# Second attention: landmark scores, their maximum and subtraction behind the sixth of eight steps of the key scores

## Chip, cores and metric

One core of one Trainium2 chip. The metric is the device time of one execution in microseconds; the median of three runs of the kernel before is 2214.03 us (2209.29 to 2220.62).

## What is computed

The reference is one transformer stretch on 4 x 1024 tokens of width 256: a linear attention, a mixture of experts (16 experts, top 2, capacity 640), a second attention and the same mixture once more, each with a layer norm ahead and added to its input. The change touches the second attention, per batch and head (16 heads of width 16, 64 landmarks):

```python
q_l = q.reshape(b, h, m, l, dh).mean(axis=3)      # 64 landmarks: means of 16 tokens
k_l = k.reshape(b, h, m, l, dh).mean(axis=3)
sim1 = jnp.einsum('bhid,bhjd->bhij', q, k_l)      # token rows
sim2 = jnp.einsum('bhid,bhjd->bhij', q_l, k_l)    # landmark scores, 64 x 64
sim3 = jnp.einsum('bhid,bhjd->bhij', q_l, k)      # key scores, 64 x 1024
attn1, attn2, attn3 = (jax.nn.softmax(s, axis=-1) for s in (sim1, sim2, sim3))
attn2_inv = _moore_penrose_pinv(attn2, 6)         # six iterations of matmuls
out = attn1 @ (attn2_inv @ (attn3 @ v))
```

## The kernel before

The program runs four blocks one after the other: linear attention, experts (names with f_), second attention (`nystrom_attention`, line 1066, names with n_), experts again (g_). All instructions are laid out without loops on the chip. Each engine has its own list of instructions and goes through it in order; semaphores, raised by the instruction that makes a thing and awaited by the one that uses it, tie the lists together. The order is written by hand in `batches` (line 1172), which every engine calls with its own four functions: `project` (layer norm, q, k, v of a tile of 128 tokens), `pairs` (landmarks and keys), `inverse` (the pseudo-inverse) and `rows` (token rows, output, routing logits). So one line of `batches` sets the place of a stage on all engines at once.

For each of the four batches `body` runs `pairs` with "open" (queries masked by head parity, `q_par`), then eight steps 0 to 7 (`PR` = 8) of key scores with the last three tiles of the previous batch's `rows` between the first of them, then "landmarks", then eight token steps, "close", the inverse and the rows.

- A step on TensorE (lines 1439 to 1451) writes two PSUM banks with two matmuls of 32 rows each, over 512 keys. Even steps use banks 0 and 1, odd steps banks 2 and 3. From step 2 on it waits until VectorE has taken the maximum of the step two before (`s3_chain`). Steps 0, 1, 4 and 5 use the row groups 0 and 1 of the array (partitions 0 to 63), steps 2, 3, 6 and 7 the groups 2 and 3.
- A step on VectorE (line 1649) takes the maximum over both banks into `max3`.
- "landmarks" on TensorE (lines 1420 to 1433): waits for rows of the previous batch, eight matmuls of 32 rows over 64 columns into banks 4 to 7 (`s2_psum`), two in each row group; then, when the combined maximum `mx` (`mx_ready`) and the subtraction (`s2_shifted`) are there, the transpose of `mx` into bank 5, whose landmark scores the subtraction has read by then.
- "landmarks" on VectorE (lines 1650 to 1661): the combined maximum `mx` of all eight steps (line 1653), then the maximum of the landmark scores (line 1657) and their subtraction into `s2` (line 1659).
- "landmarks" on ScalarE (lines 1325 to 1331): the exponential of `s2`, then the copy of the transposed maximum to `mT`.
- A token step computes the scores of 128 keys turned round (line 1474), subtracts `mT` by a further group of matmuls (line 1481), takes the exponential on ScalarE (`e3T`, line 1343) and multiplies by `v` (line 1489). The first token step stands right behind the transpose. "close" copies the sums (`b3s`, line 1337) on the way to the inverse.

In the trace an fp32 matmul is two records, and `max3`, `max2` and `s2` appear as n_max and n_s, as buffer numbers are left out.

Of the kernel before, what the change touches and what calls it, by code (L numbers as in the profile page):

```python
# [60 lines left out]
def at_least(eng, sem, count):  # L61

    if isinstance(count, int) and count <= 0:
        return
    eng.wait_ge(sem, count)
# [1000 lines left out]
def nystrom_attention(nc, core, wqkT, wvT, woT, bqk, bv, bo, rwT, rb):  # L1066
# [13 lines left out]
    PR = 8  # L1080
    ITERS = 6
    SIM1, SIM2, SIM3 = 1.0 / 64, 1.0 / 1024, 1.0 / 64
    with ExitStack() as stack:
# [76 lines left out]
        def first(b):  # L1160
            return isinstance(b, int) and b == 0
# [3 lines left out]
        def stages(slot, project, b):  # L1165

            for lag, stage in ((2, "normalise"), (3, "transpose"), (5, "v"), (4, "qk"), (1, "stats"), (6, "sums")):
                t, odd = divmod(slot - lag, 2)
                if not odd and 0 <= t < BT:
                    project(b, t, stage)  # L1170

        def batches(eng, project, pairs, inverse, rows):

            def tail(b, step):
                if not first(b + 1):
                    rows(b, BT + step)

            def body(b, more):  # L1180
                pairs(b, "open")
                tail(b - 1, 0)
                if eng is nc.tensor:
                    pairs(b, 0)
                    tail(b - 1, 1)
                else:

                    tail(b - 1, 1)
                    pairs(b, 0)
                pairs(b, 1)  # L1190
                tail(b - 1, 2)
                for step in range(2, PR):
                    pairs(b, step)
                pairs(b, "landmarks")
                for t in range(BT):
                    pairs(b, ("tokens", t))
                    if more and t >= BT - 2:
                        stages(t - BT + 2, project, b + 1)
                pairs(b, ("tokens", BT))
                pairs(b, "close")  # L1200
                if more:
                    stages(2, project, b + 1)
                for slot in range(3 * ITERS + 1):

                    for group in range(2):
                        inverse(b, (slot + 2) // 3 - 1, (slot + 2) % 3, group)
                    if more:
                        stages(slot + 3, project, b + 1)
                for step in range(BT):
                    rows(b, step)  # L1210

            for slot in range(SLOTS):
                stages(slot, project, 0)
            body(0, True)
            for b in range(1, NB - 1):
                body(b, True)
            body(NB - 1, False)
            for step in range(3):
                tail(NB - 1, step)

        with nc.Block() as block:
# [80 lines left out]
            def _(act):  # L1302
# [21 lines left out]
                def pairs(b, step):  # L1324
                    if step == "landmarks":
                        act.wait_ge(S["s2_shifted"], b + 1)
                        act.activation(s2[:, :, :], s2[:, :, :], ACT.Exp, scale=SIM2).then_inc(S["e2_ready"], 1)

                        act.wait_ge(S["mT_psum"], b + 1)
                        at_least(act, S["sT_psum"], 4 * BT * b)  # L1330
                        act.activation(mT[:, :], bank[5][:, 0:P], ACT.Copy).then_inc(S["mT_ready"], 1)
                    if step == ("tokens", 4) and not first(b):
                        routing.exponentials(act, b - 1)
                    if step == "close":
                        act.wait_ge(S["b3_psum"], 2 * (BT * b + BT))
                        at_least(act, S["b3T_psum"], b)
                        act.activation(b3s[0:33, :], bank[6][0:33, :], ACT.Copy).then_inc(S["b3_kept"], 1)
                    if isinstance(step, tuple) and step[1] < BT:
                        t = step[1]
                        act.wait_ge(S["sT_psum"], 4 * (BT * b + t + 1))  # L1340

                        at_least(act, S["b3_psum"], 2 * (BT * b + t - 1))
                        act.activation(e3T[:, t % 2, :, :, :].rearrange("p k r c -> p r k c"),
                                       psum[:, 0:4, 0:256].rearrange("p r (k c) -> p r k c", k=KD), ACT.Exp, scale=SIM3).then_inc(S["e3_ready"], 1)
# [18 lines left out]
                def rows(b, step):  # L1363
# [19 lines left out]
                    if 0 <= step - 3 < BT:  # L1383
# [3 lines left out]
                        act.activation(xrT[:, :, :], bank[6][:, 0:256].rearrange("p (k t) -> p k t", k=KD), ACT.Copy).then_inc(S["xrT_ready"], 1)  # L1387

                batches(act, project, pairs, inverse, rows)
                routing.exponentials(act, NB - 1)  # L1390

            @block.tensor
            def _(pe):
# [25 lines left out]
                def pairs(b, step):  # L1419
                    if step == "landmarks":  # L1420

                        at_least(pe, S["o_ready"], BT * b)
                        at_least(pe, S["x_chain"], 4 * BT * b - 3)
                        at_least(pe, S["logits_read"], BT * b)
                        for k in range(KD):
                            for r in range(4):
                                rows32 = slice(32 * r, 32 * r + 32)
                                ins = pe.matmul(bank[4 + r][:, 64 * k:64 * k + 64], q_par[rows32, k, :, :], k_sum[rows32, k, :], start=True, stop=True)
                                ins.then_inc(S["s2_psum"], 1)

                        pe.wait_ge(S["mx_ready"], b + 1)
                        pe.wait_ge(S["s2_shifted"], b + 1)
                        pe.transpose(bank[5][:, 0:P], mx[:, :], ident).then_inc(S["mT_psum"], 1)
# [146 lines left out]
                def row_logits(i):  # L1580
# [3 lines left out]
                    ins.then_inc(S["logits_psum"], 1)  # L1584

                batches(pe, project, pairs, inverse, rows)
                routing.count(pe, NB - 1, bank[7])

            @block.vector
            def _(dve):  # L1590
# [47 lines left out]
                def pairs(b, step):  # L1638
# [7 lines left out]
                    if isinstance(step, int):  # L1646
                        pr, c = step // 2 * 2, step % 2
                        dve.wait_ge(S["s3_psum"], 2 * (PR * b + step + 1))
                        dve.tensor_reduce(max3[:, c, pr:pr + 2], psum[:, 2 * (step % 2):2 * (step % 2) + 2, :], AX_X, ALU.max).then_inc(S["s3_chain"], 1)
                    if step == "landmarks":  # L1650
                        dve.wait_ge(S["s3_chain"], PR * b + PR)
                        at_least(dve, S["mT_psum"], b)
                        dve.tensor_tensor(mx[:, :].rearrange("p (r c) -> p c r", c=32)[:, 0:KD, :], max3[:, 0, :].rearrange("p (k r) -> p k r", k=KD),
                                          max3[:, 1, :].rearrange("p (k r) -> p k r", k=KD), ALU.max).then_inc(S["mx_ready"], 1)
                        s2_ps = psum[:, 4:8, 0:P].rearrange("p r (k j) -> p k r j", k=KD)
                        dve.wait_ge(S["s2_psum"], 8 * b + 8)
                        dve.tensor_reduce(max2[:, :].rearrange("p (k r) -> p k r", k=KD), s2_ps, AX_X, ALU.max).then_inc(S["s2_chain"], 1)
                        dve.wait_ge(S["s2_chain"], 3 * b + 1)
                        dve.tensor_tensor(s2[:, :, :].rearrange("p (k r) j -> p k r j", k=KD), s2_ps,
                                          max2[:, :].rearrange("p (k r) -> p k r", k=KD).unsqueeze(3).to_broadcast([P, KD, 4, 64]),  # L1660
                                          ALU.subtract).then_inc(S["s2_shifted"], 1)
# [47 lines left out]
                def rows(b, step):  # L1709
# [38 lines left out]
                    if 0 <= step - 3 < BT:  # L1748
                        i = BT * b + step - 3
                        dve.wait_ge(S["logits_psum"], i + 1)  # L1750
                        dve.tensor_tensor(routing.logits[:, step - 3, :], bank[6][:, 256:272], bias_r[:, :], ALU.add).then_inc(S["logits_read"], 1)

                batches(dve, project, pairs, inverse, rows)
                dve.wait_ge(S["logits_read"], NT)
                for k in range(1, routing.STEPS + 1):
# [81 lines left out]
```

## Time and profile before

| | |
|---|---|
| median of three runs | 2214.03 us |
| the profiled execution | 2218.76 us, its span 2216.9 us |
| mean granted clock of TensorE | 0.921 of 2.4 GHz |
| busy: TensorE, VectorE, ScalarE, GpSimd | 1911.1, 1182.2, 774.3, 851.0 us |
| second attention in the span | about 980 to 1705 us |
| transpose of the combined maximum, batches 0 to 3 | at 1050.17, 1213.47, 1379.01 and 1542.33 us |

Times in the trace are counted in us from the start of the span. PE is TensorE, PEld its weight loads, DVE VectorE, ACT ScalarE, POOL GpSimd. A row of the time order has start, duration, engine, line, operation, what is written from what, count, and in brackets the idle time ahead of it with what ended it.

### The profile page before, as it was taken

Reading aid. Unit: us, or ns where it says so; the run is one execution under the profiler, and the core shown is the slowest. Engines: PE = TensorE matmul, PEld = TensorE weight load, DVE = VectorE, ACT = ScalarE, POOL = GpSimd, SP = SyncE. Lnnn points to the kernel's source line nnn. Section 1 sums busy time; section 2 is a strip of 40 time slices with the busy share of each in tenths; the row PEclk is TensorE's granted clock in tenths of the full one; section 3 lists DMA queues with packets and bytes.
Section 4 is the critical chain, followed back from the end, with each engine's and each line's share of the span. In section 5 each row is a group of like instructions: output and inputs, shape, how many; then the busy total and the mean of one; then the engine's idle time right before and its main releaser. Section 6 shows DMA issues by size and latency. Waiting matters only on the chain. (4 is left out here: it accounts for less than half of the span.)

```text
span 2216.9 us, 48126 instructions
## 1 busy us (share of the span) xinstructions
PE 1911.1 (86%) x19420; PEld 1689.4 (76%) x19420; DVE 1182.2 (53%) x2980; ACT 774.3 (35%) x1337; POOL 851.0 (38%) x670
## 2 busy tenths in 40 slices
PE   5888888639999999947988988988891999999998
PEld 4666666539999999945865865866771999999997
DVE  4777777624444444415366566566462544444443
ACT  2222222124455444412332322332221544455543
POOL 1223333446555566521111321321314456555564
PEclk9999999769999999977997997997985999999999
DMA  9400110134344444351000000000102454344442
GB/s 365 202 11 22 35 40 30 50 122 120 99 124 109 128 128 108 75 124 36 3 1 20 27 15 20 27 16 20 41 11 74 117 129 120 100 121 109 128 116 24
DMA packets 108536, 175.70 MB, mean 79 GB/s; under 512 B 13777, under 2 KB 89041, under 8 KB 106321
## 3 DMA queue, kind: packets, MB, share of 16 engines
q1 hardware_dynamic: 79184, 135.32, 18.4%
q0 software_dynamic: 29184, 38.03, 9.0%
q8 instruction: 119, 1.95, 0.4%
q14 instruction: 49, 0.39, 0.1%
HBM read 104.31 MB, written 69.01 MB: 78 GB/s over the span
## 5 line engine op out<-in xcount | busy, mean ns | idle before, releaser
L956 PE MATMUL psum<-f_e_w_high,f_e_hT_high 128*128 128x256 f32 x640 | 182.7, 285 | 8.1 <-DVE f_e_hT_low L1046 4.1
L956 PE MATMUL psum<-g_e_w_high,g_e_hT_high 128*128 128x256 f32 x640 | 182.6, 285 | 8.1 <-DVE g_e_hT_low L1046 4.1
L985 ACT ACTIVATE f_e_h<-psum,expert_b 128x640 f32<-128x640 f32 x128 | 101.9, 796 | 243.0 <-PE psum L943 243.0
L985 ACT ACTIVATE g_e_h<-psum,expert_b 128x640 f32<-128x640 f32 x128 | 101.9, 796 | 242.4 <-PE psum L943 242.4
L957 PE MATMUL psum<-f_e_w_low,f_e_hT_high 128*128 128x256 f32 x640 | 179.3, 280 | 0.0
L957 PE MATMUL psum<-g_e_w_low,g_e_hT_high 128*128 128x256 f32 x640 | 179.3, 280 | 0.0
L958 PE MATMUL psum<-f_e_w_high,f_e_hT_low 128*128 128x256 f32 x640 | 179.2, 280 | 0.0
L958 PE MATMUL psum<-g_e_w_high,g_e_hT_low 128*128 128x256 f32 x640 | 179.2, 280 | 0.0
L941 PE MATMUL psum<-g_e_tokT_high,g_e_w_high 128*128 128x320 f32 x512 | 163.3, 319 | 1.5 <-issue 1.5
L941 PE MATMUL psum<-f_e_tokT_high,f_e_w_high 128*128 128x320 f32 x512 | 163.1, 318 | 1.5 <-DVE f_e_tokT_low L1016 1.5
L943 PE MATMUL psum<-g_e_tokT_high,g_e_w_low 128*128 128x320 f32 x512 | 159.3, 311 | 0.0
L942 PE MATMUL psum<-g_e_tokT_low,g_e_w_high 128*128 128x320 f32 x512 | 159.3, 311 | 0.0
L942 PE MATMUL psum<-f_e_tokT_low,f_e_w_high 128*128 128x320 f32 x512 | 159.1, 311 | 0.0
L943 PE MATMUL psum<-f_e_tokT_high,f_e_w_low 128*128 128x320 f32 x512 | 159.0, 311 | 0.0
L1046 DVE TENSOR_TENSOR f_e_hT_low<-f_e_h,f_e_hT_high 128x640 fp32r<-128x640 f32 x128 | 103.9, 822 | 89.7 <-ACT f_e_hT_high L989 87.5
L1046 DVE TENSOR_TENSOR g_e_hT_low<-g_e_h,g_e_hT_high 128x640 fp32r<-128x640 f32 x128 | 103.9, 822 | 89.7 <-ACT g_e_hT_high L989 87.5
L886 POOL TENSOR_TENSOR f_e_w_low<-expert_w,f_e_w_high 128x2048 fp32r<-128x2048 f32 x16 | 73.5, 4596 | 195.6 <-ACT f_e_w_high L995 195.6
L886 POOL TENSOR_TENSOR g_e_w_low<-expert_w,g_e_w_high 128x2048 fp32r<-128x2048 f32 x16 | 73.5, 4597 | 195.6 <-ACT g_e_w_high L995 195.6
L901 POOL DMA_INDIRECT x_middle<-f_e_y,f_e_row_at x80 | 127.6, 1595 | 37.2 <-issue 21.2
L901 POOL DMA_INDIRECT out<-g_e_y,g_e_row_at x80 | 127.3, 1592 | 37.3 <-issue 21.3
L956 PEld LDWEIGHTS psum<-f_e_w_high,f_e_hT_high 128*128 128x128 f32 x640 | 120.4, 188 | 14.6 <-DVE f_e_hT_low L1046 7.4
L956 PEld LDWEIGHTS psum<-g_e_w_high,g_e_hT_high 128*128 128x128 f32 x640 | 120.4, 188 | 14.6 <-DVE g_e_hT_low L1046 7.4
(283 smaller groups left out, 5148.6 us busy)
## 6 DMA issues: line engine op xcount, KB each, us to landing
expert_w<-in_w SPq DMA_DIRECT2D x64, 1024.0 KB, 9.1
slots_dram<-a_zero SPq DMA_DIRECT2D x2, 10400.0 KB, 47.3
f_e_tok<-slots_dram SPq DMA_DIRECT2D x16, 650.0 KB, 10.3
g_e_tok<-slots_dram SPq DMA_DIRECT2D x16, 650.0 KB, 10.6
x_tokens_a<-in_x SPq DMA_DIRECT2D x4, 1024.0 KB, 10.5
x_middle<-x_tokens_a SPq DMA_DIRECT2D x8, 512.0 KB, 3.2
x_tokens_b<-x_middle SPq DMA_DIRECT2D x4, 1024.0 KB, 9.8
out<-x_tokens_b SPq DMA_DIRECT2D x8, 512.0 KB, 3.1
```

Source lines behind the costliest of these rows:

```text
L886: pool.tensor_tensor(w1_low[:, :, :], w1b[:, :, :], w1_high[:, :, :].bitcast(F32), ALU.subtract).then_inc(w1_split, 1)
L901: pool.indirect_dma_start(out=target[:, :], out_offset=bass.IndirectOffsetOnAxis(ap=row_at[:, v, t:t + 1], axis=0), in_=y[:, v, t, :], in_ ...
L941: pe.matmul(out, high, tokT_high[:, v, k, s], start=(k == 0), stop=False)
L942: pe.matmul(out, high, tokT_low[:, v, k, s], start=False, stop=False)
L943: ins = pe.matmul(out, low, tokT_high[:, v, k, s], start=False, stop=(k == KD - 1))
L956: pe.matmul(out, high, w2_high[:, v, c, :], start=(c == 0), stop=False)
L957: pe.matmul(out, high, w2_low[:, v, c, :], start=False, stop=False)
L958: ins = pe.matmul(out, low, w2_high[:, v, c, :], start=False, stop=(c == KF - 1))
L985: act.activation(h[:, c % RING, :].rearrange("p (a b) -> p a b", a=2), psum[:, 2 * (c % 2):2 * (c % 2) + 2, 0:HALF], ACT.Gelu, bias=b1b[:, ...
L1046: dve.tensor_tensor(hT_low[:, c, :], h[:, c % RING, :], hT_high[:, c, :].bitcast(F32), ALU.subtract).then_inc(h_split, 1)
```

## The change

The stage "landmarks" is cut in two. The landmark scores on TensorE, their maximum and subtraction on VectorE and their exponential on ScalarE keep the name and now stand behind step 5 (`PR - 3`) of the key scores. The rest is called "maximum" and stays behind step 7: the combined maximum on VectorE, its transpose on TensorE, the copy to `mT` on ScalarE. GpSimd and SyncE have nothing in either.

```diff
                 for step in range(2, PR):
                     pairs(b, step)
-                pairs(b, "landmarks")
+                    if step == PR - 3:
+                        pairs(b, "landmarks")
+                pairs(b, "maximum")
...
                     if step == "landmarks":
                         act.wait_ge(S["s2_shifted"], b + 1)
                         act.activation(s2[:, :, :], s2[:, :, :], ACT.Exp, scale=SIM2).then_inc(S["e2_ready"], 1)
-
+                    if step == "maximum":
                         act.wait_ge(S["mT_psum"], b + 1)
...
                                 ins.then_inc(S["s2_psum"], 1)
-
+                    if step == "maximum":
                         pe.wait_ge(S["mx_ready"], b + 1)
                         pe.wait_ge(S["s2_shifted"], b + 1)
                         pe.transpose(bank[5][:, 0:P], mx[:, :], ident).then_inc(S["mT_psum"], 1)
...
-                    if step == "landmarks":
+                    if step == "maximum":
                         dve.wait_ge(S["s3_chain"], PR * b + PR)
                         at_least(dve, S["mT_psum"], b)
                         dve.tensor_tensor(mx[:, :].rearrange("p (r c) -> p c r", c=32)[:, 0:KD, :], max3[:, 0, :].rearrange("p (k r) -> p k r", k=KD),
                                           max3[:, 1, :].rearrange("p (k r) -> p k r", k=KD), ALU.max).then_inc(S["mx_ready"], 1)
+                    if step == "landmarks":
                         s2_ps = psum[:, 4:8, 0:P].rearrange("p r (k j) -> p k r j", k=KD)
                         dve.wait_ge(S["s2_psum"], 8 * b + 8)
```

## Rows read from the trace of the kernel before

**Rows 1.** Time order of VectorE, first batch, steps 5 to 7 and behind them.

```profile
1043.85 1.22 DVE L1649 TENSOR_REDUCE n_max<-psum 128x2 f32<-128x1024 f32 x1 [0.49 <-PE psum L1450]
1045.56 1.22 DVE L1649 TENSOR_REDUCE n_max<-psum 128x2 f32<-128x1024 f32 x1 [0.49 <-PE psum L1450]
1047.28 1.22 DVE L1649 TENSOR_REDUCE n_max<-psum 128x2 f32<-128x1024 f32 x1 [0.49 <-PE psum L1450]
1048.53 0.17 DVE L1653 TENSOR_TENSOR n_mx<-n_max 128x8 f32<-128x8 f32 x1
1048.62 0.68 DVE L1657 TENSOR_REDUCE n_max<-psum 128x8 f32<-128x512 f32 x1
1049.33 0.69 DVE L1659 TENSOR_TENSOR n_s<-psum,n_max 128x512 f32<-128x512 f32 x1
```

**Rows 2.** Time order of TensorE, first batch, from step 2 on.

```profile
1036.56 8.93 PE L1450 MATMUL psum<-n_kT,n_q_par 32*128 32x512 f32 x20 [0.49 <-DVE n_max L1649]
...
1050.17 0.45 PE L1433 MATMUL psum<-const,n_mx 128*128 128x128 f32 x1 [2.22 <-DVE n_s L1659]
1050.55 1.24 PE L1474 MATMUL psum<-n_q_par,n_kT 32*128 32x128 f32 x16
1051.57 1.08 PE L1481 MATMUL psum<-n_mT,const 32*128 32x128 f32 x16
```

**Rows 3.** Windows: stretch, its length, busy us of five engines, granted clock, DMA.

```profile
1036.20:1050.10 13.90, 11.39 (x40) 4.69 (x40) 10.23 (x11) 0.04 (x1) 0.56 (x1) 0.50 0.00 0
1050.10:1059.90 9.80, 8.51 (x115) 7.02 (x117) 1.58 (x3) 2.88 (x4) 0.00 (x0) 0.50 0.01 2
1060.10:1066.00 5.90, 5.77 (x140) 5.00 (x138) 1.37 (x6) 2.37 (x3) 0.13 (x1) 1.00 0.01 3
...
1213.40:1220.30 6.90, 5.61 (x77) 4.75 (x79) 4.86 (x16) 2.76 (x4) 0.00 (x0) 0.50 0.01 2
1220.50:1226.00 5.50, 5.50 (x123) 4.55 (x121) 1.62 (x6) 2.14 (x3) 0.00 (x0) 1.00 0.01 3
...
1379.00:1387.60 8.60, 7.37 (x99) 6.08 (x102) 4.81 (x16) 2.82 (x4) 0.00 (x0) 0.50 0.01 2
...
1542.30:1551.40 9.10, 7.85 (x109) 6.58 (x113) 4.83 (x16) 2.84 (x4) 0.00 (x0) 0.50 0.01 2
```

**Rows 4.** Tile n_mx: idle time of the instructions that use it, by releaser.

```profile
  DVE n_s L1659: 8.9, 4
```

**Rows 5.** Time order of TensorE, second batch, around step 7.

```profile
1208.54 1.11 PE L1428 MATMUL psum<-n_k_sum,n_q_par 32*128 32x64 f32 x8
1209.44 1.06 PE L1450 MATMUL psum<-n_kT,n_q_par 32*128 32x512 f32 x2
1210.30 0.95 PE L1428 MATMUL psum<-n_k_sum,n_q_par 32*128 32x64 f32 x8
1213.47 0.45 PE L1433 MATMUL psum<-const,n_mx 128*128 128x128 f32 x1 [2.22 <-DVE n_s L1659]
```

**Rows 6.** Time order of VectorE, second batch, steps 5 and 7, and routing.

```profile
1207.15 1.23 DVE L1649 TENSOR_REDUCE n_max<-psum 128x2 f32<-128x1024 f32 x1 [0.74 <-PE psum L1450]
...
1210.58 1.22 DVE L1649 TENSOR_REDUCE n_max<-psum 128x2 f32<-128x1024 f32 x1 [0.74 <-PE psum L1450]
...
1218.21 0.29 DVE L680 TENSOR_TENSOR n_r_hot_pad<-n_r_hot 128x128 bf16<-128x128 f32 x1
```

**Rows 7.** Time order of ScalarE, first batch, behind the key scores.

```profile
1050.06 0.63 ACT L1327 ACTIVATE n_s<-n_s 128x512 f32<-128x512 f32 x1 [16.91 <-DVE n_s L1659]
1050.65 0.28 ACT L1331 ACTIVATE n_mT<-psum 128x128 f32<-128x128 f32 x1
```

**Rows 8.** Time order: closing copies of the second and fourth batch, transpose of the fourth.

```profile
1237.43 0.59 ACT L1337 ACTIVATE n_b3s<-psum 33x512 f32<-33x512 f32 x1 [1.19 <-PE psum L1489]
...
1542.33 0.45 PE L1433 MATMUL psum<-const,n_mx 128*128 128x128 f32 x1 [2.22 <-DVE n_s L1659]
...
1567.31 0.59 ACT L1337 ACTIVATE n_b3s<-psum 33x512 f32<-33x512 f32 x1 [1.20 <-PE psum L1489]
```

**Rows 9.** Time order of TensorE where the last experts begin.

```profile
1714.87 1.97 PE L920 MATMUL psum<-const,g_e_tok 128*128 128x128 f32 x8 [37.46 <-DMA g_e_tok<-slots_dram]
```

## The prediction, made before the change was run

> **What bounds the kernel now.** I read the page first (TensorE is busy for most of the span, on one core), then who waits for whom around the touched lines, then the time order of VectorE, TensorE and ScalarE in the stretch that the change touches, and last the granted clock there. That stretch exists four times, once per batch of the second attention, and all four look alike; the working below is for the first batch and is repeated with the second.
>
> In the eight steps of key scores TensorE writes two banks per step and VectorE takes a maximum of them. The maxima of steps 5, 6 and 7 start 1.71 and 1.72 us apart though one takes 1.22 [rows 1], and TensorE's row for five steps is one unbroken piece of 8.93 us [rows 2]: TensorE at half clock (granted share 0.50, so 1.2 of 2.4 GHz, [rows 3]) is the pace, and VectorE stands idle 0.49 us in each step. Then the order turns round. After the last maximum, which ends at 1047.28 + 1.22 = 1048.50, VectorE runs three instructions in a row: the combined maximum (0.17), the landmark maximum (0.68) and the subtraction (0.69) [rows 1]. TensorE has nothing to do: the transpose of the combined maximum waits for the subtraction, 8.9 us in four times [rows 4], 2.22 us each [rows 2, 5]. It starts at 1050.17, that is 1.67 us after the last key maximum ended. Behind it, in order, come the first token's scores (1050.55) and the shift that reads the transposed maximum (1051.57) [rows 2]; from there tokens, inverse and rows follow one another. So what ends last in this stretch is VectorE's tail of 1.67 us, and it is what the change takes apart.
>
> **The change, part by part.** Nothing is added or removed: eight matmuls, two VectorE instructions and one ScalarE exponential move from behind step 7 to between steps 5 and 6. No DMA and nothing on GpSimd or SyncE moves; the waits on semaphores move with their instructions.
>
> Taken off the tail. Behind the last key maximum only the combined maximum remains: 0.03 us to its start and 0.17 for itself [rows 1], then the handover to TensorE. Before, the handover from the end of the subtraction (1049.33 + 0.69 = 1050.02) to the transpose (1050.17) took 0.15 [rows 1, 2], and that includes a second wait that will then long be fulfilled; the nearest shorter handover is the 0.03 between two dependent VectorE instructions (1048.50 to 1048.53). I take 0.08, between these ends. The new tail is 0.03 + 0.17 + 0.08 = 0.28, so 1.67 - 0.28 = 1.39 us go (1.32 to 1.44).
>
> Put into the steps, on VectorE. The two moved instructions stand behind the maximum of step 5, which ends at 1045.07. Independent VectorE instructions overlap by 0.08 (1048.62 against 1048.70 in [rows 1]). The landmark maximum then starts at 1044.99 and ends at 1045.67, the subtraction runs from 1045.70 to 1046.39, the maximum of step 6 from 1046.31 (before: 1045.56) to 1047.53, and that of step 7 from 1047.45 instead of 1047.28. The idle time of two steps swallows all but 0.17 us. In the second batch, where the maxima come in uneven pairs, the same sum from 1207.15 gives 1210.76 against 1210.58, or 0.18 [rows 6]. Without the overlaps it would be 0.41. TensorE's step 7 waits only for the maximum of step 5, which does not move; nobody but the later tail waits for that of step 6.
>
> Put into the steps, on TensorE. The eight landmark matmuls are bounded by their two pieces in the second batch, 1.11 and 0.95 us [rows 5]. What they cost depends on whether they hold up steps 6 and 7. Each works on one group of 32 rows; by lines 1440 to 1451 steps 4 and 5 use groups 0 and 1, steps 6 and 7 groups 2 and 3. The trace shows that the groups run by themselves: in the second batch the first eight landmark records start at 1208.54, while the last two records of step 7, which stands ahead of them in the program, start at 1209.44 [rows 5]. Those of groups 0 and 1 slipped through beside step 7, those of groups 2 and 3 waited for it. Behind step 5 the roles swap: groups 2 and 3 are free at once, groups 0 and 1 start when step 5 is through (by 1043.85, where its maximum starts) and need 0.95, until 1044.8. VectorE asks for them at 1044.99. So I put the cost at nothing; the cover is TensorE's other row groups, with 0.2 us to spare. Without that cover the price is 0.95 to 2.06 us of delay to step 7.
>
> The Trainium skill has a rule that speaks against this: "TensorE: Matmul & The Clock Gate", section "Part 3: Packing small matmuls — row/col tiling", calls matmuls strict first in, first out, in start and end. By that rule the eight matmuls would push steps 6 and 7 back, and the saving of the four batches would lie between 1.8 us and a loss of 2.7. The starts at 1208.54 and 1209.44 in this trace contradict the rule, so it stays a rival.
>
> The moved waits. The landmark matmuls also wait for rows of the previous batch; that wait now stands ahead of step 6 with steps 6, 7 and the transpose queued behind it. It asks for logits that VectorE itself writes before its maximum of step 2, so it is fulfilled three steps earlier. ScalarE's exponential (0.63, [rows 7]) moves forward into time in which ScalarE has nothing to do; the copy of the transposed maximum behind it began 0.04 after the transpose ended (1050.62 to 1050.65 [rows 2, 7]) and was ready at 1050.93, 0.64 before the shift matmuls. It stays off the path. The routing work of VectorE behind the stretch moves forward with its queue; its last product that TensorE counts was written at 1218.50 [rows 6] while the count comes only with the fourth token.
>
> The sum per batch is 1.39 - 0.17 = **1.22 us** (0.9 to 1.27 with the bounds above), four times **4.9 us**.
>
> **What is late next, and the clock.** The tokens start 1.22 us earlier, and TensorE is still at half clock there. It rises 9.8, 6.9, 8.6 and 9.1 us behind the transpose of batches 0 to 3 [rows 3]. From the transpose to the copy that closes the tokens the second batch needs 23.96 us (1213.47 to 1237.43), the fourth 24.98 (1542.33 to 1567.31) [rows 5, 8], for the same work with 2.2 us more of half clock: 0.46 us for each. If the rise moves along with the work, 4.9 stays. If it stays where it is, each batch gives back 1.22 x 0.46 = 0.56, and 2.6 is left. If all came as soon as in the second batch, the other three would gain (2.9 + 1.7 + 2.2) x 0.46 = 3.1, and 8.0 would be saved. The fall of the clock lies ahead of everything that moves. Behind the tokens the work is serial to the end: before the experts of the last layer TensorE waits 37.46 us for tokens that come through DRAM from this attention [rows 9], so what is saved arrives there whole.
>
> **Rivals.** (1) *Landmark matmuls hold up TensorE* (slower end). Place: between steps 5 and 6. With a delay d of step 7 the batch gains 1.39 - d once d is over 0.17; it decides at d = 1.39. At 0.95 it saves 0.44, at 2.06 it loses 0.67 a batch: 1.8 saved to 2.7 lost, 2212 to 2217. For it: TensorE, not VectorE, paces these steps. Against: the rows of the second batch. (2) *The gain is eaten behind the stretch*, because the tokens are paced by something that does not move: 2214. Against: the first token's matmuls start 0.38 behind the transpose, and ScalarE's and TensorE's steps follow from there. (3) *The clock decides*: rises come so much sooner here, or fall so differently later, that more than 8 us is saved (2206 and below), or something is lost. The three runs before spread from 2209.3 to 2220.6 with the same program, so such shifts exist.
>
> **How the numbers follow.** The profiled execution took 2218.8 us, its span 2216.9; with 4.9 less it would take 2213.9. The median of the three runs is 2214.0, 4.7 lower, and the forecast is made for it: **2209.1 us**. Chances: the forecast with its clock bounds (2.6 to 8.0 saved) 0.68; rival 1 0.10; rival 2 0.07; rival 3 0.15, of which 0.08 over 11 us saved, 0.04 between, 0.03 over 11 us lost. The range takes in 8.0 saved and 2.7 lost, 2206 to 2216.7, and is widened downward to 2202 for rival 3 and a part of the runs' own spread; the upper end is 2217. A change of 0.5%, 11 us, is about what a measurement of this kernel can tell from none. Only rival 3 reaches that: faster 0.08, same 0.89, slower 0.03.
>
> **What the next profile would show.** Right: transpose 0.28 us behind the last key maximum; maximum of step 7 some 0.2 us later against step 5's than now; landmark records beside steps 5 and 6, with step 6 starting where it does now; the transpose at 1.5 us behind the start of that maximum instead of 2.9 (1047.45 to 1048.95, before 1047.28 to 1050.17). Wrong: a gap or shift of steps 6 and 7 of about 1 us (rival 1), a token loop that starts earlier and ends at the same distance from the key scores (rival 2 or the clock). The forecast fails altogether if the half-clock stretches change in number.

## The result and the profile after

The changed kernel took 2212.18 us in the median of 17 runs, the kernel before 2219.34 us in 17 runs beside them: ratio 0.997, interval 0.9955 to 0.9984, so 6.7 us less (3.5 to 10). In a second comparison (12 runs against 35) the ratio was 0.9992, interval 0.9974 to 1.001. The profiled execution took 2215.93 us, its span 2214.2, against 2218.76 and 2216.9. Forecast were 4.9 us less. So much for the sum; one of its terms was wrong, and the trace shows which.

Time order of VectorE in the changed kernel, first batch, from the maximum of step 5 on (start, us, engine, line, operation). Line numbers are two to three higher than before: 1651 is a step's maximum, 1660 and 1662 the landmark maximum and subtraction, 1655 the combined maximum.

```profile
1043.90 1.23 DVE L1651 TENSOR_REDUCE n_max<-psum 128x2 f32<-128x1024 f32 x1 [0.48 <-PE psum L1452]
1045.04 0.68 DVE L1660 TENSOR_REDUCE n_max<-psum 128x8 f32<-128x512 f32 x1
1045.76 0.69 DVE L1662 TENSOR_TENSOR n_s<-psum,n_max 128x512 f32<-128x512 f32 x1
1046.36 1.21 DVE L1651 TENSOR_REDUCE n_max<-psum 128x2 f32<-128x1024 f32 x1
1047.92 1.23 DVE L1651 TENSOR_REDUCE n_max<-psum 128x2 f32<-128x1024 f32 x1 [0.34 <-PE psum L1452]
1049.18 0.17 DVE L1655 TENSOR_TENSOR n_mx<-n_max 128x8 f32<-128x8 f32 x1
```

These answer to [rows 1]. The tail is as forecast: the last key maximum ends at 1049.15, the transpose starts at 1049.41 (next fence), 0.26 us instead of 1.67. But the maximum of step 7 starts 4.02 us behind that of step 5, where it was 3.43; forecast were 3.6. And it waits once more for TensorE (0.34 us, releaser line 1452), which by the forecast it should not.

Time order of TensorE in the changed kernel, same stretch; line 1452 is a step, 1430 the landmark matmuls, 1435 the transpose. Each matmul is two records.

```profile
1036.62 6.36 PE L1452 MATMUL psum<-n_kT,n_q_par 32*128 32x512 f32 x14 [0.49 <-DVE n_max L1651]
1041.93 0.69 PE L1430 MATMUL psum<-n_k_sum,n_q_par 32*128 32x64 f32 x4
1042.77 1.06 PE L1452 MATMUL psum<-n_kT,n_q_par 32*128 32x512 f32 x2
1043.62 0.74 PE L1430 MATMUL psum<-n_k_sum,n_q_par 32*128 32x64 f32 x10
1044.12 1.17 PE L1452 MATMUL psum<-n_kT,n_q_par 32*128 32x512 f32 x2
1044.15 0.43 PE L1430 MATMUL psum<-n_k_sum,n_q_par 32*128 32x64 f32 x2
1045.08 2.77 PE L1452 MATMUL psum<-n_kT,n_q_par 32*128 32x512 f32 x6
1049.41 0.48 PE L1435 MATMUL psum<-const,n_mx 128*128 128x128 f32 x1 [1.56 <-DVE n_mx L1655]
```

These answer to [rows 2, 5]. Of the landmark matmuls only two (four records, 1041.93) run beside step 5; the others come in one clump at 1043.62, when step 5 has passed its data through, and step 6 starts behind them at 1044.12, which is 0.22 us behind the start of step 5's maximum. Before the change it started at 1043.41, which was 0.44 ahead of the maximum of step 5 at 1043.85 [rows 1]; this is its row of then (four records):

```profile
1043.41 2.07 PE L1450 MATMUL psum<-n_kT,n_q_par 32*128 32x512 f32 x4
```

From the maximum of step 5 to the transpose it is now 5.51 us instead of 6.32 in the first batch, and 5.50 in the other three: 0.81 to 0.82 us saved per batch, 3.3 in all.

Windows of the changed kernel from the transpose to the rise of the clock, batches 0 to 3 (columns as in [rows 3]):

```profile
1049.40:1056.90 7.50, 6.27 (x81) 5.07 (x81) 1.44 (x3) 2.33 (x3) 0.00 (x0) 0.50 0.01 2
...
1214.60:1224.10 9.50, 8.28 (x113) 6.81 (x113) 4.83 (x16) 2.33 (x3) 0.00 (x0) 0.50 0.01 2
1379.40:1388.00 8.60, 7.38 (x101) 6.08 (x105) 4.85 (x16) 2.33 (x3) 0.00 (x0) 0.50 0.01 2
1541.90:1551.80 9.90, 8.68 (x117) 7.13 (x119) 4.86 (x16) 2.42 (x4) 0.00 (x0) 0.50 0.00 0
```

In sum 35.5 us at half clock, before 9.80 + 6.90 + 8.60 + 9.10 = 34.4. The batches have changed places (the first rises sooner, the second later), the sum has not moved by much. One trace per kernel wouldn't settle this, as single rises move by up to 2.6 us. But over the ten traces kept the half clock between the transposes and the copies that close the tokens sums to 31 to 36 us, and it doesn't grow by what the transposes come earlier: counted from the clock's own records it is 34.6 before, 36.1 and 33.9 in two traces of the changed kernel, and 34.7 and 31.7 in two of the next one below, whose transposes come 5.0 us earlier in all. So on the whole the rise comes forward with the work.

### The profile page after: what moved, and what is told of

Same layout as the page of the kernel before. It is cut to its first block and busy times, and to the rows that moved or that the text cites. A ratio compares the mean times of both kernels' runs of the same rounds, so it can differ in the third digit from the quotient of the medians.

```text
span 2214.2 us, 48126 instructions
## 1 busy us (share of the span) xinstructions
PE 1911.1 (86%) x19420; PEld 1684.6 (76%) x19420; DVE 1179.9 (53%) x2980; ACT 775.5 (35%) x1337; POOL 850.8 (38%) x670
```

## The experiments

The disputed term is the delay of step 7. Theory A: the hold is a matter of order in TensorE's queue, where a matmul is held as long as its row group is busy; a matmul whose row group is free passes a few matmuls that are held ahead of it, but not all. Rival B: the landmark matmuls cost TensorE 0.6 us of its own time, in whatever order. All kernels below start from the changed one.

**Groups 2 and 3 first.** The groups that are free behind step 5 come first in the program.

```diff
-                        for k in range(KD):
-                            for r in range(4):
+                        for r in (2, 3, 0, 1):
+                            for k in range(KD):
```

> The eight landmark matmuls in another order: both of group 2, both of group 3, then groups 0 and 1. Theory A (in the changed kernel the second matmuls of groups 2 and 3 were held in the queue behind those of groups 0 and 1, which waited for step 5, and so held step 6): step 7's maximum starts about 3.6 us behind that of step 5 (3.43 before the change, 4.02 with it), the transpose 5.1 us behind it (6.32 and 5.51), 1.2 us saved per batch, about 5 us in all. Rival B (the landmark matmuls cost TensorE 0.6 us of its own time in any order): 4.0 and 5.5 us as in the changed kernel, 3.3 us in all.

TensorE in this kernel, first batch:

```profile
1041.34 0.49 PE L1430 MATMUL psum<-n_k_sum,n_q_par 32*128 32x64 f32 x2
1041.49 1.06 PE L1452 MATMUL psum<-n_kT,n_q_par 32*128 32x512 f32 x2
1041.61 0.86 PE L1430 MATMUL psum<-n_k_sum,n_q_par 32*128 32x64 f32 x6
1042.34 1.06 PE L1452 MATMUL psum<-n_kT,n_q_par 32*128 32x512 f32 x2
1043.20 0.48 PE L1430 MATMUL psum<-n_k_sum,n_q_par 32*128 32x64 f32 x2
1043.22 1.22 PE L1452 MATMUL psum<-n_kT,n_q_par 32*128 32x512 f32 x2
...
1048.56 0.47 PE L1435 MATMUL psum<-const,n_mx 128*128 128x128 f32 x1 [1.56 <-DVE n_mx L1655]
```

VectorE there, the maximum of step 5 and those of steps 6 and 7, which now follow each other without a wait:

```profile
1043.48 1.23 DVE L1651 TENSOR_REDUCE n_max<-psum 128x2 f32<-128x1024 f32 x1 [0.48 <-PE psum L1452]
...
1045.94 2.36 DVE L1651 TENSOR_REDUCE n_max<-psum 128x2 f32<-128x1024 f32 x2
```

Four landmark matmuls (eight records) now run beside step 5, and step 6 starts at 1043.22, 0.26 us ahead of step 5's maximum (1043.48); it has four held matmuls ahead of it and comes when the hold ends (1043.20). The maximum of step 7 starts 3.60 us behind that one, the transpose 5.08: both as theory A said. The same eight matmuls, the same place, 0.42 us less: rival B falls.

**Groups 0 and 1 first.** The opposite order.

```diff
-                        for k in range(KD):
-                            for r in range(4):
+                        for r in range(4):
+                            for k in range(KD):
```

> The eight landmark matmuls in the order both of group 0, both of group 1, both of group 2, both of group 3, behind step 5 as in the changed kernel. Theory A (a matmul of a free group passes a few that are held ahead of it, but not all): now four matmuls are held ahead of the first of groups 2 and 3 instead of two, none of these starts beside step 5, step 6 waits for both of each, and the maximum of step 7 starts 4.3 us behind that of step 5 or later (4.02 in the changed kernel, 3.6 with groups 2 and 3 first). Rival F (groups pass one another without limit, and the hold in the changed kernel has another cause): 3.4 to 3.6 us.

This kernel ran once, for its trace. TensorE, first batch:

```profile
1032.96 6.20 PE L1452 MATMUL psum<-n_kT,n_q_par 32*128 32x512 f32 x14
1038.95 1.15 PE L1430 MATMUL psum<-n_k_sum,n_q_par 32*128 32x64 f32 x16
1039.88 3.74 PE L1452 MATMUL psum<-n_kT,n_q_par 32*128 32x512 f32 x8
```

VectorE, the maxima of steps 5 and 7:

```profile
1039.23 1.22 DVE L1651 TENSOR_REDUCE n_max<-psum 128x2 f32<-128x1024 f32 x1 [0.49 <-PE psum L1452]
...
1043.68 1.23 DVE L1651 TENSOR_REDUCE n_max<-psum 128x2 f32<-128x1024 f32 x1 [0.48 <-PE psum L1452]
```

None of the eight runs beside step 5 any more: all sixteen records stand in one clump that starts when step 5 has passed its data through, and step 6 follows 0.93 us later. The maximum of step 7 starts 4.45 us behind that of step 5. With two landmark matmuls held ahead, the free ones went through; with four held ahead, none did, nor did the second pair in the changed kernel. Rival F falls, theory A stands. Whether the limit counts matmuls or their weight loads wasn't tried.

**TensorE's part of the change alone.** The matmuls behind step 5, VectorE and ScalarE in the old order.

```diff
-                    if step == PR - 3:
+                    if step == PR - 3 and eng is nc.tensor:
                         pairs(b, "landmarks")
-                pairs(b, "maximum")
+                if eng is nc.tensor:
+                    pairs(b, "maximum")
+                elif eng is nc.vector:
+                    pairs(b, "maximum")
+                    pairs(b, "landmarks")
+                else:
+                    pairs(b, "landmarks")
+                    pairs(b, "maximum")
```

> One part of the change alone: the landmark matmuls on TensorE stand behind step 5, while VectorE and ScalarE keep the order of the kernel before. Theory A (TensorE's queue delays step 7): the maximum of step 7 starts 4.0 us behind that of step 5, the tail stays at 1.67 us, the transpose comes 6.9 us behind that maximum (6.32 before), 0.6 us lost per batch, about 2.3 us slower than before in all. Rival C (the delay came from VectorE's moved instructions, which take the maximum of step 6 later): 3.43 and 6.32 us as before, the same time.

The maxima of steps 5 and 7 and the transpose in this kernel, first batch:

```profile
1046.32 1.22 DVE L1658 TENSOR_REDUCE n_max<-psum 128x2 f32<-128x1024 f32 x1 [0.48 <-PE psum L1459]
...
1050.34 1.22 DVE L1658 TENSOR_REDUCE n_max<-psum 128x2 f32<-128x1024 f32 x1 [0.48 <-PE psum L1459]
...
1053.23 0.45 PE L1442 MATMUL psum<-const,n_mx 128*128 128x128 f32 x1 [2.97 <-DVE n_s L1669]
```

The maximum of step 7 starts 4.02 us behind that of step 5, with nothing moved on VectorE, and the transpose 6.91 us behind it: 0.59 us lost per batch. The ratio is 1.0028 (1.0006 to 1.0051). So the whole delay of the changed kernel comes from TensorE's queue; what VectorE adds (0.17 us by the forecast) lies under it.

**The stage behind step 3.** There groups 0 and 1 are the free ones and come first as written, and four steps of VectorE's idle time follow.

```diff
-                    if step == PR - 3:
+                    if step == PR - 5:
```

> The landmark stage stands behind step 3 instead of step 5, where the matmuls of groups 0 and 1 come first in the queue and are free, and four steps of idle time of VectorE follow. Theory A (order in the queue): step 4 isn't held, the maximum of step 7 starts where it did before the change, the transpose 1.4 us earlier (10.07 us behind the maximum of step 2 in the first batch, against 11.46 before the change and 10.64 with it): 5.6 us in all. Rival B (0.6 us of TensorE in any order): 10.7 us, 3.3 us in all.

Both theories missed what sets this one, though the time of B came close: the transpose comes 10.78 us behind the maximum of step 2, ratio 0.9982 (0.9964 to 1.0001). VectorE and then TensorE in this kernel, first batch, from the maximum of step 3 on:

```profile
1042.92 1.22 DVE L1651 TENSOR_REDUCE n_max<-psum 128x2 f32<-128x1024 f32 x1 [0.48 <-PE psum L1452]
1044.07 0.68 DVE L1660 TENSOR_REDUCE n_max<-psum 128x8 f32<-128x512 f32 x1
1044.78 0.69 DVE L1662 TENSOR_TENSOR n_s<-psum,n_max 128x512 f32<-128x512 f32 x1
1045.39 2.35 DVE L1651 TENSOR_REDUCE n_max<-psum 128x2 f32<-128x1024 f32 x2
1048.80 1.22 DVE L1651 TENSOR_REDUCE n_max<-psum 128x2 f32<-128x1024 f32 x1 [1.06 <-PE psum L1452]
```

```profile
1043.67 2.77 PE L1452 MATMUL psum<-n_kT,n_q_par 32*128 32x512 f32 x6
1046.65 3.78 PE L1452 MATMUL psum<-n_kT,n_q_par 32*128 32x512 f32 x8 [0.21 <-DVE n_max L1651]
```

TensorE waits until 1046.65 for the maximum of step 4, which frees the banks of step 6. The maxima of steps 3 and 4 before the change:

```profile
1040.41 1.23 DVE L1649 TENSOR_REDUCE n_max<-psum 128x2 f32<-128x1024 f32 x1 [0.48 <-PE psum L1450]
1042.13 1.23 DVE L1649 TENSOR_REDUCE n_max<-psum 128x2 f32<-128x1024 f32 x1 [0.49 <-PE psum L1450]
```

VectorE's idle 0.49 us per step isn't a reserve there. Before the change step 6 started on TensorE at 1043.41, only 0.05 us behind the end of the maximum of step 4 (1042.13 + 1.23 = 1043.36). Now that maximum starts 2.47 us behind that of step 3 instead of 1.72, and the one of step 6 starts 5.88 us behind it instead of 5.15: two steps on, the 0.75 us are there almost whole (0.73), and not only what exceeds 0.49. Behind step 5 such a delay reaches no matmul of a step, since no step needs the banks of steps 6 and 7. That is new theory G.

**TensorE's part behind step 3, VectorE's behind step 5.**

```diff
-                    if step == PR - 3:
+                    if step == (PR - 5 if eng is nc.tensor else PR - 3):
```

> TensorE's landmark matmuls behind step 3, VectorE's maximum and subtraction behind step 5 (ScalarE's exponential as well). Theory G (behind step 3 the whole stage lost because VectorE's 1.37 us there took the banks of step 4 later, for which TensorE's step 6 waited; the matmuls cost nothing there since groups 0 and 1 come first and are free): the maximum of step 7 starts 3.6 us behind that of step 5, the transpose 5.1 us behind it, as with groups 2 and 3 first behind step 5, so 1.2 us saved per batch, 3 to 5 us in all. Rival B (0.6 us of TensorE's time wherever they stand): maximum of step 7 later by 0.6 against the maximum of step 2.

The maximum of step 7 starts 3.60 us behind that of step 5, the transpose 5.07, as theory G said. From the maximum of step 2 to the transpose it is 10.37 us against 11.46 before the change, so 1.09 saved; 0.16 us is lost in step 4, which here follows the landmark matmuls and for which G had put nothing. The ratio is 0.9979 (0.9966 to 0.9992).

**Does the stretch reach the end?** First the changed kernel once more, then a longer tail.

> The changed kernel once more, beside the kernel before on the same chip, for the time per granted clock of each run. Theory A (the saving is what the stretch gives: 5.5 us from the maximum of step 5 to the transpose against 6.32, 0.81 in each of four batches): at the same mean granted clock the changed kernel is 3.3 us faster, and what is beyond that goes with a higher mean clock. Theory B (more is saved further behind, at equal clock): 7 us at the same mean clock.

Its stretch is the same to 0.01 us (5.51 us in the first batch, 5.50 in the others). Its ratio is the 0.9992 of the second comparison above; its time at equal clock stands in the table below.

> The changed kernel with four idle copies of 512 elements on VectorE between the maximum of step 7 and the combined maximum, so that the transpose comes later by 4 times a copy (0.69 us for one out of PSUM in the trace, less 0.08 of overlap: about 2.4 us per batch, 9.8 us in all). Theory A (the path from the transpose to the end is serial): at equal granted clock the time grows by the whole delay of the four transposes against the changed kernel. Rival D (the clock takes a part, as its rise doesn't move with the work): by 0.54 of it, about 5 us. Rival E (something else paces the tokens): by less than 2 us.

```diff
+        spare = B.sb("n_spare", [P, 4, 2, PR, 32])
...
                     if step == "maximum":
+                        for n in range(4):
+                            dve.tensor_copy(spare[:, n, :, :, :], v[:, 2 * n:2 * n + 2, :, 0:32])
                         dve.wait_ge(S["s3_chain"], PR * b + PR)
```

VectorE of the longer tail, first batch, from the maximum of step 7 on:

```profile
1049.57 1.22 DVE L1652 TENSOR_REDUCE n_max<-psum 128x2 f32<-128x1024 f32 x1 [0.34 <-PE psum L1453]
1050.71 1.42 DVE L1655 COPY n_spare<-n_v 128x512 f32<-128x512 f32 x4
1052.05 0.16 DVE L1658 TENSOR_TENSOR n_mx<-n_max 128x8 f32<-128x8 f32 x1
```

The four copies take 1.42 us together, not 2.4 (about 0.36 each, from SBUF to SBUF, where the copy out of PSUM that I went by took 0.69), so the tail is 1.48 instead of 0.26 and the delay 1.22 per batch, 4.9 in all. And once more groups 2 and 3 first, ratio 0.998 (0.9961 to 0.9998), in the first comparison 0.9997 (0.9979 to 1.0015):

> Groups 2 and 3 first, once more, for a better interval. Theory A: the stretch is 1.24 us shorter per batch, 5 us in all at equal granted clock. Rival D (a part of the saving is given back behind it): 3.3 us as in the first run.

The plain times can hardly rank these kernels. The kernel before alone spreads from 2205.08 to 2229.17 us over 64 runs, and its time goes with the mean granted clock of the run: one straight line through all 166 runs of this study (one offset per kernel, one slope) gives 1.40 us for each 0.001 of mean clock and leaves 2.0 us of scatter. So each kernel is compared at equal mean clock. (The 64 runs come from two chips, which agree at equal clock to 0.4 ± 1.0 us.) Such a comparison shows a little less than the whole of a saving, because what is saved here is time at half clock: taking 1 us of it out raises the mean by (0.922 - 0.5) / 2217 = 0.00019, and the line gives 0.27 us for that. Of each microsecond in the stretch 0.73 should show. This factor is an estimate that was worked out after the runs; what was expected of them didn't have it.

| kernel | stretch, four batches | of it 0.73 | measured at equal clock |
|---|---|---|---|
| changed, first and second comparison | -3.3 | -2.4 | -3.5 ± 1.1, -2.1 ± 1.2 |
| groups 2 and 3 first, twice | -5.0 | -3.6 | -3.5 ± 1.2, -3.7 ± 1.2 |
| stage behind step 3 | -2.7 | -2.0 | -2.5 ± 1.2 |
| split places | -4.4 | -3.2 | -2.7 ± 1.2 |
| TensorE's part alone | +2.4 | +1.7 | +2.5 ± 1.3 |
| longer tail | +1.6 | +1.2 | +1.2 ± 1.2 |

The stretch is the time from the maximum of step 2 to the transpose against the kernel before. The expected values lie within the measured intervals, that of the first comparison just at its edge, with both signs among them. One line through all runs, with each kernel's stretch in place of its offset, shows 0.78 ± 0.13 us for each microsecond in the stretch. That fits the 0.73. It does not fit rival D's 0.54, nor theory A without the factor, which asks for 1. The longer tail is 4.1 ± 1.4 us slower than the changed kernel at equal clock, where rival E allowed less than 2. Theory B of the repeat (7 us saved at equal clock) fails against 3.5 and 2.1.

The traces say the same without the factor. In all forty batches of the ten traces the time from the transpose to the closing copy follows from its own half clock alone, 0.45 us for each microsecond (the first batch with an offset of its own), and at most 0.11 us is left over, whichever way the transpose had moved. So but for that the tokens behind it take up nothing of what the stretch gives.

Of the 6.7 us of the first comparison some 2.4 are the 3.3 of the stretch as they show at equal clock, and some 2.8 go with the mean clock: 0.9244 in those runs against 0.9224 in the 64 runs of the kernel before (0.0020; the clocks of the 17 runs beside them are not on record). The other 1.5 lie within the interval. In the second comparison the clock was 0.9236.

Groups 2 and 3 first has the shortest stretch of all, 0.42 us per batch under the changed kernel. In the time of the whole kernel the runs don't tell the two apart.

## Why the prediction was right, and where not

- **The bottleneck of the stretch**: right. VectorE's tail behind the last key maximum was what ended last; taking two instructions out of it moved the transpose.
- **Taken off the tail**: 1.39 us forecast (0.28 left), 1.41 measured (0.26 left).
- **Put into the steps, on VectorE**: 0.17 us, shown by the kernel with groups 2 and 3 first, where TensorE no longer hides it (3.60 against 3.43 us). That "the idle time of two steps swallows all but 0.17 us" holds behind step 5, and not behind step 3.
- **Put into the steps, on TensorE**: wrong, and the one step that failed. "I put the cost at nothing" with groups 2 and 3 "free at once". They were free, but only their first matmuls got there; the second ones stood behind four held matmuls of groups 0 and 1, and step 6 behind them. Step 7 came 0.59 us later, between my nothing and the 0.95 of rival 1. So the batch gained 0.82 instead of 1.22, and four of them 3.3 instead of 4.9.
- **The rule of the Trainium skill** ("TensorE: Matmul & The Clock Gate", "Part 3: Packing small matmuls — row/col tiling": matmuls strictly in order) was weighed against the trace as all or nothing. Taken literally it is contradicted here: landmark matmuls at 1041.93 start ahead of step 5's second records at 1042.77. But the overtaking has a limit that the rows of before could not show, since there only two landmark matmuls were ever held ahead of a free one.
- **What is late next, and the clock**: the bounds held; the half-clock stretches sum to about the same, and the delay put in by hand shows in the time of the whole kernel (4.1 ± 1.4 us for 4.9 in the stretch). The price of 0.46 us for each us of half clock holds too: in the second batch 2.6 us more of it made the tokens 25.21 us long (1214.54 to 1239.75) instead of 23.96.
- **The rivals**: rival 1 had the right place and a price too high; rival 2 did not occur; rival 3, the clock, has a part in that one comparison says 6.7 and the next 1.8 us: some 2.8 of the 6.7 go with it.
- **Luck**: the forecast time, 2209.1, came within 3.1 us of the 2212.18 because two things pulled against each other. It went by a median of three runs that lay 5.3 us under that of 17, and the clock of the measured runs added to a saving that was smaller than forecast.

## What to carry to other kernels

An engine that waits in every step of a two-bank exchange doesn't thereby have time to give. Here VectorE's idle time could be filled for 0.17 us behind the last step whose banks were needed again; two steps earlier the other engine paid for it two steps on. Matmuls of a row group that is free go into the program ahead of those whose group is busy, as here two held ones were overtaken and four were not. And a saving of 0.1 to 0.2% is read in the stretch itself, in time differences that repeat to 0.01 us, while whole times are compared at equal granted clock.

## What was not expected of the hardware

Matmuls on different row groups overtake each other on TensorE, but past two held ones and not past four (records at 1041.93 and 1043.62 in the changed kernel; none of 16 beside step 5 with groups 0 and 1 first). So what is said ahead of every engine, that it goes through its list in order, does not hold strictly for TensorE. And one program's time varies by 24 us over 64 runs, most of it with the share of the full clock that a run is granted: 1.40 us for 0.001, which leaves 2.0 us of the 5.3 us by which the runs scatter.
